# Two chained recurrences on 8 cores: second layer's input weights loaded ahead of x, zero matmuls moved, and a low pass put ahead of a lot of input products

### What is the reference?

```python
def L0(h, x, W, b, alpha):            # W: 512 x 1024
    Wh, Wz = W[:, :512], W[:, 512:]
    for t in range(128):
        gate = sigmoid(h @ Wh.T + x[:, t] @ Wz.T + b)
        h = tanh(h * (1 - alpha) + gate * x[:, t])      # hs[:, t] = h
def L1(x, h, Wx, Wh, b):              # Wx, Wh: 512 x 512
    for t in range(128):
        h = tanh(x[:, t] @ Wx + b + h @ Wh)             # hs[:, t] = h
x = x + L0(cond_1024, x, L0_cond_W, L0_cond_b, L0_cond_alpha)   # x: 128 x 128 x 512 f32
return x + L1(x, cond_1024, L1_cond_Wx, L1_cond_Wh, L1_cond_b)
```

### What does the change do?

The load of wx goes ahead of x. The scale of wx gets a group of its own (IN1) and is found while x lands; ScalarE then scales wx in place, rounds it, and GpSimd cuts its low half by a plain subtraction. The recurrent weights of the second layer get the group REC1; their four pieces are rounded in slots 3 to 6 and cut in slots 4 to 7. The eight zero matmuls behind the turned peak of x become eight ahead of it (once six peak parts are made), two behind it and three behind the spread of the scales. In each slot the second layer's low pass (`product_lo(1, ...)`) is put ahead of the first lot of input products. The first layer's recurrent weights are rounded and cut in four pieces instead of two.

```diff
@block.sync
             load_w(0, W_IN, wz)
             load_w(0, W_REC, wh0)
+            load_w(1, W_IN, wx)
             for n, (begin, end) in enumerate(zip(X_ENDS, X_ENDS[1:])):
                 sp.dma_start(x_in[:, begin:end], x[:, begin:end]).then_inc(x_loaded[n], DMA_INC)
-            load_w(1, W_IN, wx)
             load_w(1, W_REC, wh1)
...
-SUM1, TURN1, SPREAD1, TAKE1 = 0, 0, 1, 2
+TURN1, SPREAD1, TAKE1, ROUND1 = 0, 1, 2, 3
+GROUPS = FIRST, IN1, REC1 = range(3)
+GROUP_SIZE = (3, 1, 1)
...
@block.tensor
-            turn_squares(0)
-            spread_early(0)
+            for group in (FIRST, IN1):
+                turn_squares(group)
+                spread_early(group)
+            pe.wait_ge(x_peak_part_made, len(X_ENDS) - 4)
             keep_warm(WARM)
             turn_x_peak()
-            keep_warm(WARM)
+            keep_warm(2)
             spread_set(0)
+            keep_warm(3)
...
                 if t is not None:
                     first_product(t)
-                input_products(lots[0])
                 if u is not None:
                     if u == 0:
                         pe.wait_ge(w_lo_made[1][W_REC], W_PIECES)
                     pe.wait_ge(hi_made[1], nth_state(1, u - 1))
                     product_lo(1, u, range(K), range(K))
+                input_products(lots[0])
                 if u is not None:
                     pe.wait_ge(lo_made[1], nth_state(1, u - 1))
                     product_hi(1, u, range(K), range(K)).then_inc(rec_done[1], 1)
                 input_products(lots[1])
                 if at == TURN1:
-                    turn_squares(1)
+                    turn_squares(REC1)
                 if at == SPREAD1:
-                    spread_early(1)
                     spread_set(1)
...
@block.scalar
+            def grow_w(layer, which, n):
+                part = w_part(w_raw[layer][which], n)
+                nc.scalar.activation(part, part, ACT.Copy, scale=early[IN1][:, 0:1]).then_inc(w_grown, 1)
...
-            act.wait_ge(early_made[0], 1)
             for n in range(W_PARTS):
-                round_w(0, W_IN, n, early[0][:, W_IN:W_IN + 1], W_PARTS)
-            sum_weight_squares(1, W_IN, 0)
+                sum_weight_squares(1, W_IN, n)
+            act.wait_ge(early_made[FIRST], 1)
+            for n in range(W_PARTS):
+                round_w(0, W_IN, n, early[FIRST][:, W_IN:W_IN + 1], W_PARTS)
+            act.wait_ge(early_made[IN1], 1)
+            for n in range(W_PARTS):
+                grow_w(1, W_IN, n)
+            for n in range(W_PARTS):
+                act.wait_ge(w_grown, n + 1)
+                round_w(1, W_IN, n, 1.0, W_PARTS)
+            sum_weight_squares(1, W_REC, 0)
             load_scales(0)
-            for n in range(W_PARTS):
-                round_w(0, W_REC, n, scales[0][:, C_REC:C_REC + 1], W_PARTS)
+            for n in range(W_PIECES):
+                round_w(0, W_REC, n, scales[0][:, C_REC:C_REC + 1], W_PIECES)
+            sum_weight_squares(1, W_REC, 1)
             round_first(1)
-            sum_weight_squares(1, W_IN, 1)
-            sum_weight_squares(1, W_REC, 0)
...
-                if at == SUM1:
-                    sum_weight_squares(1, W_REC, 1)
                 if at == TAKE1:
-                    act.wait_ge(early_made[1], 1)
                     load_scales(1)
-                if TAKE1 <= at < TAKE1 + W_PIECES:
-                    for n in range(2):
-                        which, piece = divmod(2 * (at - TAKE1) + n, W_PIECES)
-                        round_w(1, which, piece, scales[1][:, C_REC:C_REC + 1] if which else early[1][:, W_IN:W_IN + 1],
-                                W_PIECES)
+                if ROUND1 <= at < ROUND1 + W_PIECES:
+                    round_w(1, W_REC, at - ROUND1, scales[1][:, C_REC:C_REC + 1], W_PIECES)
...
@block.vector
-            sum_parts_of_squares(0)
-            find_early(0)
-            take_early(0)
-            for n in range(len(X_ENDS) - 1):
-                if 3 <= n < 3 + W_PARTS:
-                    cut_w(0, W_IN, n - 3, early[0][:, W_IN:W_IN + 1], W_PARTS)
+            sum_parts_of_squares(FIRST)
+            find_caps(FIRST)
+            find_early(FIRST)
+            add_input_cap(0)
+            add_state_cap(0)
+            take_early(FIRST)
+            sum_parts_of_squares(IN1)
+            find_x_peak_part(0)
+            find_caps(IN1)
+            find_early(IN1)
+            add_input_cap(1)
+            find_x_peak_part(1)
+            take_early(IN1)
+            dve.wait_ge(alpha_loaded, DMA_INC)
+            nc.vector.tensor_scalar(leak[:, :], alpha_in[:, :], -1.0, 1.0, ALU.mult, ALU.add).then_inc(leak_made, 1)
+            for n in range(2, len(X_ENDS) - 1):
+                if n < 2 + W_PARTS:
+                    cut_w(0, W_IN, n - 2, early[FIRST][:, W_IN:W_IN + 1], W_PARTS)
                 find_x_peak_part(n)
             find_x_cap()
             find_scales(0)
...
                 if at == TURN1:
-                    sum_parts_of_squares(1)
+                    sum_parts_of_squares(REC1)
                 if at == SPREAD1:
-                    find_early(1)
+                    find_caps(REC1)
+                    add_state_cap(1)
                     find_scales(1)
                 if at == TAKE1:
-                    take_early(1)
                     take_scales(1)
                     dve.wait_ge(scales_made[1], 1)
                     fill_scale_row(1)
-                if TAKE1 <= at < TAKE1 + W_PIECES:
-                    for n in range(2):
-                        which, n = divmod(2 * (at - TAKE1) + n, W_PIECES)
-                        cut_w(1, which, n, scales[1][:, C_REC:C_REC + 1] if which else early[1][:, W_IN:W_IN + 1], W_PIECES)
+                if ROUND1 < at <= ROUND1 + W_PIECES:
+                    cut_w(1, W_REC, at - ROUND1 - 1, scales[1][:, C_REC:C_REC + 1], W_PIECES)
...
@block.gpsimd
+            def cut_grown(layer, which, n):
+                pool.wait_ge(w_hi_made[layer][which], n + 1)
+                nc.gpsimd.tensor_tensor(w_part(w_lo[layer][which], n), w_part(w_raw[layer][which], n),
+                                        w_part(w_hi[layer][which], n), ALU.subtract).then_inc(w_lo_made[layer][which], 1)
...
             pool.wait_ge(b_loaded, 6 * DMA_INC)
-            pool.wait_ge(early_made[0], 1)
             for n in range(len(BIAS_ROWS)):
                 split_bias(0, n)
+            for n in range(W_PARTS):
+                cut_grown(1, W_IN, n)
```

More of the change, by code:

```diff
@@ L94, in cond_recurrences @@
         squares = sb("squares", [P, K * K * P // W_PARTS], BF16)
[L95 to L102, removed]
+        square_parts, square_sum, top, field, caps, early_exp, early_bits, early = (
+            [sb(f"{name}{n}", [rows, GROUP_SIZE[n], *more], dt) for n in GROUPS]
+            for name, rows, more, dt in (("square_parts", P, (W_PARTS,), F32), ("square_sum", P, (), F32), ("top", 1, (), F32),
+                                         ("field", 1, (), I32), ("caps", 1, (), F32), ("early_exp", 1, (), I32),
+                                         ("early_bits", 1, (), I32), ("early", P, (), F32)))
         x_peak_parts = sb("x_peak_parts", [P, len(X_ENDS) - 1])
@@ L141, in cond_recurrences @@
         gate = [a[:, :2 * K // 2 * B].rearrange("p (k b two) -> p k b two", k=K // 2, two=2) for a in gate_bank]
-        spare = [gate_bank[0], acc1_bank[1]]
-        top_row = [a[0:1, P:4 * P].rearrange("p (n q) -> p n q", n=3) for a in spare]
-        early_spread, spread = [a[:, P - 3:P] for a in spare], [a[:, P - 7:P - 3] for a in spare]
+        spare = [gate_bank[0], gate_bank[0], acc1_bank[1]]
+        top_row = [a[0:1, P:P + GROUP_SIZE[n] * P].rearrange("p (n q) -> p n q", q=P) for n, a in enumerate(spare)]
+        x_top_row = top_row[FIRST][:, 0]
+        early_spread = [gate_bank[0][:, P - 3 * n - 3:P - 3 * n - 3 + GROUP_SIZE[n]] for n in (FIRST, IN1)]
+        spread = [a[:, P - 12:P - 8] for a in (gate_bank[0], acc1_bank[1])]
         warm_out = gate_bank[1][:, :]
@@ L152, in cond_recurrences @@
         b_step, scale_row_made = per_layer(sem, "b_step"), per_layer(sem, "scale_row_made")
-        square_part_made, square_made, squares_turned, early_step, early_sent, early_made = (
-            per_layer(sem, n) for n in ("square_part_made", "square_made", "squares_turned", "early_step", "early_sent",
-                                        "early_made"))
+        square_part_made, square_made, squares_turned, cap_step, early_step, early_sent, early_made = (
+            [sem(f"{name}{n}") for n in GROUPS] for name in (
+                "square_part_made", "square_made", "squares_turned", "cap_step", "early_step", "early_sent", "early_made"))
+        w_grown = sem("w_grown")
         offset_made, set_step, set_sent, scales_made = (
@@ L233, in keep_warm, with turn_squares, spread_early @@
                 mm.then_inc(warmed, 1)
[L235 to L245, removed]
+            def turn_squares(group):
```

(102 more changed lines are left out.)

### What did one profiled run look like?

The page is one execution under the profiler, slowest core; times in us unless marked ns, Lnnn a source line. Parts: engine busy times, 40 slices in busy tenths (PEclk is TensorE's granted clock), DMA queues, the critical chain, the costliest instruction groups (busy, mean ns, idle before and its releaser), DMA issues.

```text
span 390.9 us, 23113 instructions; the slowest of 8 cores (384.3 to 390.9 us)
## 1 busy us (share of the span) xinstructions
PE 334.0 (85%) x9950; PEld 313.2 (80%) x9950; DVE 274.5 (70%) x1230; ACT 245.2 (63%) x1176; POOL 129.3 (33%) x348
## 2 busy tenths in 40 slices
PE   0226642699999999999999999999999999999973
PEld 0103542699999999999999999999999999998863
DVE  0296457777777777777777777777777777776631
ACT  3423434567777777777777777777777677666621
POOL 2070136133333333333333333333333333333310
PEclk9985665589999999999999999999999999998866
DMA  7991000000001000000000000000000000100000
GB/s 148 323 317 75 3 2 0 3 4 6 30 3 34 3 32 5 30 5 31 7 30 6 31 5 31 6 30 4 33 4 32 5 32 3 32 5 30 4 31 29
DMA packets 5299, 14.12 MB, mean 36 GB/s; under 512 B 838, under 2 KB 1094, under 8 KB 5196
## 3 DMA queue, kind: packets, MB, share of 16 engines
q1 hardware_dynamic: 4896, 12.59, 10.2%
q10 hardware_dynamic: 300, 0.05, 0.1%
HBM read 8.44 MB, written 4.19 MB: 32 GB/s over the span
## 4 chain that ended last, share of the span: by engine, by line
PE 77%; DVE 10%; issue 6%; DMA 3%; ACT 3%; POOL 1%; SPq 0%; ACTq 0%; POOLq 0%; DVEq 0%
PE acc L297 27%; PE acc L287 24%; PE acc L270 15%; PE acc L272 7%; DMA w_rec<-wh 3%; PE acc L267 2%; DVE x_peak_parts L527 2%; DVE w_lo_in L570 2%; ACT h L449 1%; DVE arg L622 1%; PE gate L232 1%; DVE w_lo_rec L570 1%; DVE z L609 1%; ACT h_parts L454 1%; POOL outs L770 0%
## 5 line engine op out<-in xcount | busy, mean ns | idle before, releaser
L287 PE MATMUL acc<-h_parts,w_lo_rec 128*128 128x16 f16 x4096 | 160.7, 170 | 16.1 <-ACT h_parts L454 11.3
L297 PE MATMUL acc<-h_parts,w_hi_rec 128*128 128x32 f16 x4096 | 156.1, 178 | 1.2 <-DVE h_parts L630 1.1
L287 PEld LDWEIGHTS acc<-h_parts,w_lo_rec 128*128 128x128 f16 x4096 | 134.5, 97 | 23.0 <-ACT h_parts L454 13.6
L609 DVE TENSOR_REDUCE z<-acc 128x64 f32<-128x128 f32 (+1 forms) x381 | 93.6, 247 | 78.2 <-PE acc L297 55.7
L297 PEld LDWEIGHTS acc<-h_parts,w_hi_rec 128*128 128x128 f16 x4096 | 129.9, 96 | 5.6 <-DVE h_parts L630 1.7
L270 PE MATMUL acc<-x_parts,w_hi_in 128*128 128x128 f16 (+1 forms) x768 | 123.7, 248 | 0.0
L272 PE MATMUL acc<-x_parts,w_lo_in 128*128 128x64 f16 (+1 forms) x768 | 113.4, 210 | 0.0
L727 POOL TENSOR_TENSOR x_leaked<-h,leak 128x64 f32<-128x64 f32 x127 | 42.3, 333 | 212.7 <-DVE h_parts L630 212.7
L630 DVE SCALAR_TENSOR_TENSOR h_parts<-h,h_parts 128x64 f16<-128x64 f32 (+1 forms) x381 | 81.7, 241 | 8.0 <-ACT h_parts L474 4.4
L449 ACT ACTIVATE h<-arg 128x32 f32<-128x32 f32 x256 | 50.7, 228 | 41.0 <-DVE arg L622 39.7
L443 ACT ACTIVATE gate<-z 128x32 f32<-128x32 f32 x256 | 51.2, 201 | 40.0 <-DVE z L609 19.4
(11 more groups left out here) (90 smaller groups left out, 167.9 us busy)
## 6 DMA issues: line engine op xcount, KB each, us to landing
out<-outs SPq DMA_DIRECT2D x15, 256.0 KB, 2.3
x_in<-x SPq DMA_DIRECT2D x7, 512.0 KB, 15.3
w_rec<-wh SPq DMA_DIRECT2D x4, 512.0 KB, 14.8
w_in<-wz SPq DMA_DIRECT2D x2, 512.0 KB, 7.0
w_in<-wx SPq DMA_DIRECT2D x2, 512.0 KB, 17.4
x_in<-x SPq DMA_DIRECT2D x2, 256.0 KB, 16.7
out<-outs SPq DMA_DIRECT2D x1, 192.0 KB, 1.9
b_rows<-b ACTq DMA_DIRECT2D x6, 2.0 KB
```

Of the source, the lines that this page charges most:

```text
L287: mm = nc.tensor.matmul(acc[:, 0, at, :], w_lo[layer][W_REC][:, k, g * P:(g + 1) * P], h_parts[layer][:, k, 0, :], start=first and step == ...
L297: mm = nc.tensor.matmul(acc[:, :, at, :], w_hi[layer][W_REC][:, k, g * P:(g + 1) * P], h_parts[layer][:, k, :, :], start=False, stop=k == ...
L609: nc.vector.tensor_reduce(z[layer][:, of(ks), :], acc(chunk), AXIS.X, ALU.add).then_inc(z_made[layer], 1)
```

### How fast was the old version?

| quantity | value |
|---|---|
| time, median of 3 runs | 391.68 us (391.3 to 392.29) |
| the profiled execution's own time | 392.67 us |
| its span on the slowest core | 390.9 us |
| spans of the 8 cores | 384.3 to 390.9 us |
| TensorE matmul busy | 334.0 us (85%) |
| VectorE, ScalarE, GpSimd busy | 274.5, 245.2, 129.3 us |
| chain that ended last: TensorE, VectorE, "issue" | 77%, 10%, 6% |

### Faster or slower?

New time over old: 0.9862, so faster.

| | before | after |
|---|---|---|
| time, median | 391.65 us (391.3 to 392.29, 4 runs) | 386.25 us (385.06 to 387.75, 4 runs) |
| ratio to before | | 0.9862, 95% interval 0.982 to 0.9905 |
| profiled execution: own time, span | 392.67, 390.9 us | 385.06, 383.3 us |
| spans of the 8 cores | 384.3 to 390.9 us | 380.2 to 383.3 us |

The account below looks back on a forecast made before the run. The prediction took TensorE to bound the kernel from slot 8 on, with gains possible only before 80 us. Its terms, +2.3 - 1.6 - 5.6 - 1.2 - 1.0 = -7.1 us, gave 384.6 us, range 380.5 to 389.0 us.

Parts of the forecast that it names:

- Slots 2 and 3: First layer's chain: cuts of w_in's low halves (1.77 and 2.54 us) and roundings (about 1.3 us) all taken off, -5.6 us.
- Slot 1: Early slot in the first layer's chain: loses some seven small operations, -1.2 us.
- Slots 4 on: Second layer's recurrent weights, now one piece a slot and cut a slot later, partly hide: 1.0 us less.
- The lead-in: Before the first steps: about eleven small operations among the peak parts and x landing later; peak 2.3 us later.
- VectorE and not the load of x sets the peak: Lead-in: the last peak parts run back to back, so VectorE sets the peak; no separate size given.
- The zero matmuls: Lead-in: eight hold TensorE until 34.55 though scale bits are ready at 32.90; with two left there, -1.6 us.
- The full stretch: From slot 8 on, TensorE-bound: moving the first lot behind the low pass leaves the stream as long, counted zero.
- the feared stall of 0.1 us a slot: Low pass waits for second layer's rounded state in some 120 slots: +12 us, about 397 us; slower by over 0.3%: 0.07.

### Why was the prediction right?

The main cause of the gain is that the second layer's input weights are no longer rounded and cut between the first layer's steps in slots 2 and 3. From step 2 to step 4 the kernel took 11.05 us before and 5.07 after; with those eight operations alone put back into the changed kernel it took 11.01 us there, and 390.06 us in all instead of 386.25. So 3.8 us of the time hang on them, less than the stretch itself shows, because later stretches became shorter when they were put back.

- **Slots 2 and 3, predicted -5.6 us, measured -5.98.** The two cuts and the roundings ahead of them stood one behind the other in the chain of waits, so their durations could be added.
- **Slot 1, predicted -1.2 for seven small operations taken out, measured -0.82.** No experiment took this alone.
- **Slots 4 on, predicted -1.0 for the recurrent weights rounded and cut one piece a slot:** step 4 to 6 gave -1.58 and step 6 to 12 +0.14, where the recurrent pieces are now cut. With the input weights put back in slots 2 and 3, step 4 to 6 took 5.36 us instead of 6.26, so the recurrent pieces are not all that sets this stretch.
- **The lead-in, the peak of x predicted 2.3 us later for eleven small operations among its parts and a later load of x.** It came 1.97 us later, but in good part for another reason: VectorE stood still behind GpSimd, whose splitting of the bias now starts at 13.17 instead of 18.70. On the slowest core, from the sum of squares to the first scale taken, the kernel took 3.30 us before and 4.53 after, 1.23 us more; the small operations behind that added about 1.3, and the cuts of the first layer's weights lost 0.54 (3.07 to 2.53). With GpSimd's start put back the peak still came 18.09 us behind the sum of squares instead of 17.45, in a single run: VectorE then waited for the sum of wx's squares on seven cores and for x on three. That VectorE and not the load of x sets the peak held on six of the changed kernel's eight cores; the other two waited for x, 0.56 and 0.87 us.
- **The zero matmuls, predicted -1.6 for six fewer ahead of the spread of the scales.** They gave -0.81 from peak to scales, half of it: eight of them now delay the turn of the peak instead (peak's reduction at 32.65, turn at 33.75). With their old placing this stretch took 4.52 us instead of 3.74.
- **Step 0 to 1, not predicted, -1.01.** It takes 4.3 to 4.4 or 5.1 to 5.3 us on different cores of the same kernel, and the granted clock goes with it (0.90 to 0.93 or 0.57 in the changed kernel). Cores at a like clock gained only 0.1 to 0.2 us (4.43 to 4.30, 5.32 to 5.11). The rest is that seven cores instead of three had the higher clock, and no run showed the change to decide that, so it may be chance.
- **The full stretch, predicted zero, measured -0.17 us in 243.** The new order cost nothing while TensorE was full; the feared stall of 0.1 us a slot did not come.
- **The end, not in the sum, +2.00 us.** This is the missing term. The prediction looked for what lies before 80 us and for the full stretch, and left out the last slots, where the first layer is done and the low pass waits for a state. There the lot that used to fill the wait now comes behind it. Of the 64 pairs of outputs, with the lot alone put ahead again, pair 61 to 62 took 4.61 us instead of 5.38, pair 51 to 64 took 61.29 instead of 61.92, and the kernel 384.29 us instead of 386.25. With the new order alone put into the kernel before, pair 61 to 62 took 5.24 us instead of 4.25, pair 51 to 64 took 60.99 instead of 59.92, and the kernel 393.27 us instead of 391.41. So the order costs 0.6 to 1.1 us there by the traces, 0.8 by the median span of all cores, and some 1.9 by the times, whose spread is of that size.
- **Open.** The other 0.9 to 1.4 us at the end go with the granted clock. Over the 30 us that begin 25 us behind pair 51 it was 0.66 on all cores of the changed kernel, and 0.77 or 0.83 in the kernel before; a window of 5 us at the same place of the work (9 us apart) stands below. With the old order put back, two cores of eight had 0.82 there and took 59.9 us, six had 0.64 to 0.66 and took 61.2 to 61.3. With the new order alone in the kernel before, the clock stayed at 0.77 or 0.83. What decides between them wasn't settled.

That the total came within 1.7 us is in part luck. The terms that the prediction had come to -7.1 us in the traces as well, but only because the lead-in was 0.5 us worse and the slots 0.4 us better than forecast; and the end, which it left out, was set off in part by the clock from step 0 to 1.

The clock at the end of the changed kernel, then of the kernel before (window, its us, busy us by engine, clock, DMA):

```profile
345.00:350.00 5.00, 4.76 (x138) 4.57 (x135) 3.19 (x16) 3.28 (x17) 1.70 (x5) 0.50 0.01 3
```

```profile
354.00:359.00 5.00, 4.70 (x148) 4.51 (x145) 3.51 (x17) 3.54 (x19) 1.91 (x7) 0.78 0.04 11
```

### What carries over to other kernels?

Where the chain of waits shows work of a later stage between the steps of a recurrence, its durations add up to what moving it gives in that stretch; here 5.6 us were read and 6.0 came, of which 3.8 reached the time when the work alone was put back. An order that is free while an engine is full has to be priced again for the slots at the end, where the same work used to fill a wait; here that cost 0.6 to 1.1 us. And a wait that is taken away gives only the distance to the next one behind it: with the bias put back behind the scales, VectorE no longer stood behind GpSimd at the first scale, and on most cores it waited for wx instead.

### What did the runs show of the hardware?

A VectorE operation on three elements took 1.08 us instead of 0.16 while GpSimd ran a subtraction: it started at 17.32 and ended at 18.40, and GpSimd's ran from 17.23 to 18.38. The next but one did the same beside a cast (0.46 us, to 19.09; the cast ended at 19.07). With the bias moved away the first took 0.15 or 0.16 us on all cores. The Trainium skill's page "SBUF — State Buffer", section "Who interferes with whom", says that a VectorE instruction in a mode that uses the port pair shared with GpSimd contends with it: whoever issues first holds the pair for the whole instruction, and the other one blocks. The trace agrees with the blocking, with the two ends 0.02 us apart; the mode of the instruction is not in the trace. In the seven profiled executions, 110 operations of this kind (`tensor_scalar`) on three elements began inside one of GpSimd's instructions with at least 0.2 us of it left, and 109 of them ended 0.02 us behind it. The same kind of operation on a single element never waited: 222 of them began so, and each took 0.13 or 0.14 us.

The granted clock parted cores that run the same program: step 0 to 1 took 4.3 us on some cores (clock 0.90 to 0.93 in the changed kernel) and 5.1 on others (0.57), and two such groups (4.4 and 5.3 us in the kernel before) stood in every profiled execution, with the zero matmuls in either place. A change that is worth less than this 0.8 us can't be read from one core.
